# Linear attention: products by 128 queries with masked blocks, or by 32-column tiles of TensorE with 33 moving columns

**Profile.** One profiled execution on the slowest core, in us unless ns is written; L12 is line 12 of the kernel. 1 busy time (PEld: TensorE's weight loads), 2 busy tenths in 40 slices (PEclk: granted clock), 3 DMA queues, 4 the chain that ended last, 5 costly groups with the idle time before them and its releaser, 6 DMA issues. The chain is left out here.

```text
span 2983.0 us, 59565 instructions
## 1 busy us (share of the span) xinstructions
PE 2861.5 (96%) x19856; PEld 2404.5 (81%) x19856; DVE 1749.3 (59%) x3562; ACT 1385.2 (46%) x3699; POOL 1293.1 (43%) x1628
## 2 busy tenths in 40 slices
PE   8988999999999999999669999999999999999997
PEld 6867888888888888888558888888888888888875
DVE  3434444444444444444456777777777777777764
ACT  3322222222222222222156666666667667666662
POOL 3442111111111111111247677676676676676663
PEclk9998999999999999999879999999999999999998
DMA  4432111111111111110311111111011111111100
GB/s 139 129 114 75 43 43 37 39 42 42 42 42 42 42 42 42 42 42 32 98 35 46 33 46 56 45 48 52 32 51 50 45 53 47 32 56 45 45 29 22
DMA packets 78846, 151.99 MB, mean 51 GB/s; under 512 B 16656, under 2 KB 16656, under 8 KB 78256
## 3 DMA queue, kind: packets, MB, share of 16 engines
q1 hardware_dynamic: 78768, 150.98, 16.1%
HBM read 101.47 MB, written 49.48 MB: 51 GB/s over the span
## 5 line engine op out<-in xcount | busy, mean ns | idle before, releaser
L1251 ACT ACTIVATE stage<-b_sim,b_shift,b_q_inv 128x121 f32<-128x121 f32 x1024 | 449.7, 450 | 233.1 <-DVE b_shift L1431 231.3
L366 POOL TENSOR_TENSOR a_kv_prev<-a_kv_sum,a_own_head 128x264 f32<-128x264 f32 x96 | 70.9, 758 | 698.8 <-DVE a_kv_sum L469 465.3
L1132 POOL TENSOR_TENSOR stage<-stage,b_inv 128x484 f32<-128x484 f32 x256 | 255.5, 998 | 167.6 <-DVE b_inv L1440 167.6
L574 PE MATMUL a_attb<-a_v_own,a_att 128*128 128x132 f32 x2048 | 264.4, 276 | 0.0
L574 PEld LDWEIGHTS a_attb<-a_v_own,a_att 128*128 128x128 f32 x2048 | 247.6, 190 | 1.3
L189 PE MATMUL b_proj<-b_wo_hi,b_ot_hi 128*128 128x512 f32 x512 | 214.9, 420 | 0.0
L189 PE MATMUL b_proj<-b_wq_hi,b_xt_hi 128*128 128x512 f32 x512 | 213.8, 418 | 0.0
L1251 ACT ACTIVATION_READ_ACCUMULATOR stage<-b_sim,b_shift,b_q_inv 128x1 f32 x1024 | 203.6, 199 | 0.0
L189 PE MATMUL b_proj<-b_wq_lo,b_xt_hi 128*128 128x512 f32 x512 | 202.9, 396 | 0.0
L189 PE MATMUL b_proj<-b_wq_hi,b_xt_lo 128*128 128x512 f32 x512 | 202.8, 396 | 0.0
L189 PE MATMUL b_proj<-b_wo_hi,b_ot_lo 128*128 128x512 f32 x512 | 202.3, 395 | 0.0
(11 more groups left out here) (199 smaller groups left out, 7702.1 us busy)
## 6 DMA issues: line engine op xcount, KB each, us to landing
a_x_in<-in_x SPq DMA_DIRECT2D x64, 256.0 KB, 2.6
a_x_res<-in_x SPq DMA_DIRECT2D x64, 256.0 KB, 2.6
x_scratch<-a_x_out SPq DMA_DIRECT2D x64, 256.0 KB, 2.0
b_x_in<-x_scratch SPq DMA_DIRECT2D x64, 256.0 KB, 2.6
b_x_res<-x_scratch SPq DMA_DIRECT2D x64, 256.0 KB, 2.7
out<-b_y_out SPq DMA_DIRECT2D x64, 256.0 KB, 2.0
keys_scratch<-c_kt SPq DMA_DIRECT2D x16, 488.0 KB, 6.2
b_kt_stage<-keys_scratch SPq DMA_DIRECT2D x16, 488.0 KB, 3.9
```

What stands on the lines that cost most here:

```text
L366: pool.tensor_tensor(kv_prev[:, 2 * j:2 * j + 2].rearrange("p g (h c) -> p g h c", h=HG), kv_sum[:, j].rearrange("p g (h c) -> p g h c", h ...
L574: last = pe.matmul(out, att[:, h, g, :], v_block(t.pair, g, h), start=(h == 0 and t.chunk == 0), stop=(h == HG - 1))
L1132: pool.tensor_tensor(prob[:, t.pair, heads, 0:KEYS], prob[:, t.pair, heads, 0:KEYS], inv[:, t.pair, heads].unsqueeze(2).broadcast_to([P, 4 ...
L1251: act.activation(prob[:, t.pair, n, 0:KEYS], sim.bank(t, f"sim{g}")[:, (n - 4 * g) * KPAD:(n - 4 * g) * KPAD + KEYS], ACT.Exp, bias=shift[ ...
```

**Starting point.**

| | before |
|---|---|
| median of 3 runs | 2985.15 us (2981.95 to 2987.29) |
| the profiled execution: time, span | 2984.8 us, 2983.0 us |
| TensorE matmul busy, share of the span | 2861.5 us, 96% |
| TensorE weight load busy | 2404.5 us, 81% |
| VectorE, ScalarE, GpSimd busy | 59%, 46%, 43% |
| granted TensorE clock, mean | 0.982 of full |
| matmuls of line 574 (numerators): records, busy, mean | 2048, 264.4 us, 276 ns |

**Reference program.**

```python
phi_q = jax.nn.elu(split_heads(q)) + 1.0        # B, H, N chunks of 128, 128, D = 32
phi_k = jax.nn.elu(split_heads(k)) + 1.0
kv = jnp.einsum('bhncd,bhnce->bhnde', phi_k, vh)
zk = phi_k.sum(axis=3)
S_prev, Z_prev = ...                            # sums of kv and zk over the earlier chunks
A = jnp.where(tril, jnp.einsum('bhncd,bhnsd->bhncs', phi_q, phi_k), 0.0)
num = jnp.einsum('bhncs,bhnse->bhnce', A, vh) + jnp.einsum('bhncd,bhnde->bhnce', phi_q, S_prev)
den = A.sum(-1) + jnp.einsum('bhncd,bhnd->bhnc', phi_q, Z_prev) + EPS
y = num / den[..., None]
```

**Modification.** The array is used as four column tiles, each writing 32 PSUM partitions. For every group and head the numerators become four matmuls, each of 32 queries (the stationary operand, 128 x 32) against the head's own 33 columns. The product with the carried sum is also cut into four by queries, with its 132 moving columns kept. Each head's key-value sum is one matmul of 32 features by 33 columns, written to that head's 32 partitions. `v_own` holds 33 columns for each head and no zeros. The sums in PSUM and SBUF are 33 columns wide for each group instead of 132, and GpSimd spreads them into the blocks with the `own_head` mask.

```diff
@@ -226,11 +226,11 @@
         phi_k = sb("a_phi_k", [P, 4, E])
 
 
-        v_own = sb("a_v_own", [P, 2, GROUPS * HG * (GV + DV)])
+        v_own = sb("a_v_own", [P, 2, GROUPS, HG, DV])
         phi_qt = sb("a_phi_qt", [P, 2, GROUPS, P])
         phi_kt = sb("a_phi_kt", [P, GROUPS, P])
         att = sb("a_att", [P, HG, GROUPS, P])
-        kv_sum = sb("a_kv_sum", [P, 2, GROUPS // 2, GV])
+        kv_sum = sb("a_kv_sum", [P, 2, GROUPS // 2, DV])
         kv_prev = sb("a_kv_prev", [P, GROUPS, GV])
         den = sb("a_den", [P, HEADS])
         den_inv = sb("a_den_inv", [P, HEADS])
@@ -251,7 +251,7 @@
         res_loaded = [sem(f"a_res_loaded{i}") for i in range(2)]
         stored = [sem(f"a_stored{i}") for i in range(2)]
         consts_loaded, next_w_loaded = sem("a_consts_loaded"), sem("a_next_w_loaded")
-        ident_done, consts_done, zeros_done = sem("a_ident_done"), sem("a_consts_done"), sem("a_zeros_done")
+        ident_done, consts_done, ones_done = sem("a_ident_done"), sem("a_consts_done"), sem("a_ones_done")
         stats_done, moments_done, var_done, rstd_done, xn_done = sem("a_stats_done"), sem("a_moments_done"), sem("a_var_done"), sem("a_rstd_done"), sem("a_xn_done")
         xt_hi_done, xt_lo_done = sem("a_xt_hi_done"), sem("a_xt_lo_done")
         neg_done, expo_done, phi_done, v_done = sem("a_neg_done"), sem("a_expo_done"), sem("a_phi_done"), sem("a_v_done")
@@ -272,14 +272,6 @@
         def kv_items(t):
 
             return t.batch(6, min(2 * t.chunk + 2, 6))
-
-        def v_diag(buf, g):
-
-            return v_own[:, buf, :].rearrange("p (g h c) -> p g h c", g=GROUPS, h=HG)[:, g, :, 0:DV]
-
-        def v_block(buf, g, h):
-            at = g * HG * (GV + DV) + h * GV
-            return v_own[:, buf, at:at + GV]
 
         block = ctx.enter_context(nc.Block())
 
@@ -345,10 +337,7 @@
                     pool.wait_ge(var_done, t.count(1, 1))
                     pool.tensor_tensor(rstd[:, p], var_eps[:, p], half[:], ALU.pow).then_inc(rstd_done, 1)
                 if s.base is None and s.off == 1:
-                    pool.memset(v_own[:], 0.0).then_inc(zeros_done, 1)
-                    pool.wait_ge(zeros_done, 1)
-
-                    pool.memset(v_own[:, :, :].rearrange("p t (a c) -> p (t a) c", c=GV + DV)[:, :, D1:DV], 1.0).then_inc(zeros_done, 1)
+                    pool.memset(v_own[:].rearrange("p t g h c -> p (t g h) c")[:, :, D1:DV], 1.0).then_inc(ones_done, 1)
                 t = s - LW
                 if t.exists():
                     pool.wait_ge(res_loaded[t.pair], t.halves(16, 16))
@@ -364,7 +353,7 @@
 
                         pool.wait_ge(num_full, t.count(2, j + 1))
                         pool.tensor_tensor(kv_prev[:, 2 * j:2 * j + 2].rearrange("p g (h c) -> p g h c", h=HG),
-                                           kv_sum[:, j].rearrange("p g (h c) -> p g h c", h=HG),
+                                           kv_sum[:, j].unsqueeze(2).broadcast_to([P, 2, HG, DV]),
                                            own_head[:].unsqueeze(1).broadcast_to([P, 2, HG, DV]),
                                            ALU.mult).then_inc(kv_prev_done, 1)
 
@@ -416,9 +405,9 @@
                 t = s - LQ
                 if t.exists():
                     act.wait_ge(proj.full, proj.filled(t, "v"))
-                    own = v_own[:, t.pair, :].rearrange("p (a c) -> p a c", c=GV + DV)[:, :, 0:D1]
+                    own = v_own[:, t.pair].rearrange("p g h c -> p (g h) c")[:, :, 0:D1]
                     if not t.after(1):
-                        act.wait_ge(zeros_done, 2)
+                        act.wait_ge(ones_done, 1)
                     if t.after(2):
                         act.wait_ge(num_full, t.count(2, -2))
                         act.wait_ge(kv_full, kv_items(t - 2))
@@ -459,7 +448,7 @@
                 if not t.exists() or t.chunk == TILES_PER_BATCH - 1:
                     return
                 dve.wait_ge(kv_full, t.batch(6, 2 * t.chunk + j + 1))
-                bank = kv_banks[j][:, 0:2 * GV].rearrange("p (g c) -> p g c", g=2)
+                bank = kv_banks[j][:, 0:2 * DV].rearrange("p (g c) -> p g c", g=2)
                 if t.chunk == 0:
                     if t.after(4):
                         dve.wait_ge(kv_prev_done, t.batch(6, j - 1))
@@ -566,13 +555,18 @@
                 bank = num_banks[j]
                 pe.wait_ge(att_done, t.count(HG, HG))
                 for g in (2 * j, 2 * j + 1):
-                    out = bank[:, (g - 2 * j) * GV:(g - 2 * j + 1) * GV]
+                    at = (g - 2 * j) * GV
                     if t.chunk > 0:
                         pe.wait_ge(kv_prev_done, t.batch(6, 2 * (t.chunk - 1) + j + 1))
-                        pe.matmul(out, phi_qt[:, t.pair, g, :], kv_prev[:, g, :], start=True, stop=False)
+                        for c in range(P // D1):
+                            queries = slice(D1 * c, D1 * (c + 1))
+                            pe.matmul(bank[queries, at:at + GV], phi_qt[:, t.pair, g, queries], kv_prev[:, g, :],
+                                      start=True, stop=False, tile_position=(0, D1 * c))
                     for h in range(HG):
-                        last = pe.matmul(out, att[:, h, g, :], v_block(t.pair, g, h),
-                                         start=(h == 0 and t.chunk == 0), stop=(h == HG - 1))
+                        for c in range(P // D1):
+                            queries = slice(D1 * c, D1 * (c + 1))
+                            last = pe.matmul(bank[queries, at + h * DV:at + (h + 1) * DV], att[:, h, g, queries], v_own[:, t.pair, g, h, :],
+                                             start=(t.chunk == 0), stop=(t.chunk == 0 or h == HG - 1), tile_position=(0, D1 * c))
                 last.then_inc(num_full, 1)
 
             def key_values(t, j):
@@ -580,8 +574,10 @@
                 if t.chunk == TILES_PER_BATCH - 1:
                     return
                 for g in (2 * j, 2 * j + 1):
-                    last = pe.matmul(kv_banks[j][:, (g - 2 * j) * GV:(g - 2 * j + 1) * GV],
-                                     phi_k[:, t.off % 4, g * P:(g + 1) * P], v_diag(t.pair, g), start=True, stop=True)
+                    for h in range(HG):
+                        at = (g - 2 * j) * DV
+                        last = pe.matmul(kv_banks[j][D1 * h:D1 * (h + 1), at:at + DV], phi_k[:, t.off % 4, g * P + D1 * h:g * P + D1 * (h + 1)],
+                                         v_own[:, t.pair, g, h, :], start=True, stop=True, tile_position=(0, D1 * h))
                 last.then_inc(kv_full, 1)
 
             def step(s):
```

**Outcome.** New time over old: 0.9554, so faster.

| | before | after |
|---|---|---|
| median | 2985.82 us (4 runs) | 2853.48 us (4 runs, 2847.26 to 2853.74) |
| ratio | | 0.9554, 95% interval 0.9537 to 0.957 |
| span of the profiled execution | 2983.0 us | 2851.6 us |
| TensorE matmul records | 19856 | 28304 |
| packets of the instruction queue | 46 | 182 |

The kernel is 132 us, 4.5%, faster. From the page after: the engines' busy time, then the DMA queue that brings instructions.

What follows compares the result with a forecast made beforehand. TensorE was taken to bound linear attention; at 24 ns a pair, 0.5 us less per tile in the numerators and 0.12 us in 48 tiles' sums made some 35 us, giving 2950 us, between 2885 and 3030.

Steps and rivals of the forecast that it cites:

- TensorE as the bound: Linear attention: TensorE busy for all 1080 us at full clock, so time saved on it comes straight off the end.
- the shorter additions of VectorE and GpSimd are off the path: Linear attention: VectorE is busy half of the 1080 us; its and GpSimd's shorter additions were given no gain.
- The product with the carried sum would stay near 0.9 us a tile: Carried-sum product: 32 pairs instead of 8, as many moving columns, near 0.9 us if four column tiles run side by side.
- A small pair would cost 24 ns: Numerators and key-value sums: 24 ns per weight load and matmul, saving 0.5 us per tile and 0.12 us in 48 tiles.
- a bound from above: Row-tiled matmuls at about 26 ns were taken as the upper bound for one pair whose streaming no longer binds.
- the prediction's terms: Per tile: carried sum near 0.9 us, numerators 0.5 us under 3.6 us, key-value sums 0.12 us under 0.9 us.
- That TensorE's queue can't be fed at the pace of small pairs: Runs of 192 pairs: 30 ns each, 5.8 us where they took 5.4, kernel near 3010 us; chance of slower 0.30.

**Why the prediction missed the size.**

The forecast was faster, 2950 us, between 2885 and 3030; measured were 2853.48 us. The direction and the place were right, the gain was nearly four times as large: 132 us where 35 were forecast.

**The main cause.** Before, each matmul record of the numerators took 112 ns on the whole array, and two things each asked for that time: loading 128 stationary columns, and streaming 132 moving ones. The change cuts both at once, by four, and four tiles work side by side, so that a small pair (a weight load and its matmul) starts every 9 ns. The four pairs that replace a record take 36 ns together in place of 112. Four kernels show that neither cut is worth anything alone; in brackets is the kernel before, run beside each:

| | 132 moving columns | 33 moving columns |
|---|---|---|
| 128 queries stationary | 2985.8 us (before), a record 112 ns | 2977.0 us (2981.3), a record 111 ns |
| tiles of 32 queries | 3015.0 us (2981.3), a pair 29 ns | 2853.5 us (2985.8; the change), a pair 9 ns |

(The kernel of 2977.0 us also had the key-value sums of the change; the granted clock fell in eight of its tiles, which cost 12 us in 300 to 1250 us. The kernel of 3015.0 us also lost 11 us to pauses.) With tiles of 64 queries and 33 moving columns a pair took 29 ns, 58 ns within one of the two tiles, and the kernel 2859.9 us: the load's time goes with its stationary columns, and different tiles load at the same time. The Trainium skill, "TensorE: Matmul & The Clock Gate", section "LDWEIGHTS (loading the stationary operand)", says that a load of P columns takes P / 1.2 ns, whatever the rows. An estimate from that figure is 107 ns for 128 columns and 53 ns for 64. The traces agree within a tenth: 111 ns, and 58 ns for each of two tiles.

**TensorE as the bound: right.** It was said that time on TensorE comes straight off the end. It was busy for all of linear attention before, and with the key-value sums alone in tiles the step shrank by 0.36 us in 48 tiles and the kernel by 17 us. That the shorter additions of VectorE and GpSimd are off the path was right too: those 17 us leave nothing for them, and after the change TensorE waited for VectorE in 2.7 us of 950.

**The product with the carried sum would stay near 0.9 us a tile in column tiles: right as far as it went.** Its eight small matmul records take 0.22 to 0.25 us in each of the four groups, until the numerators behind them start. That they had to be in tiles was not seen. With the carried-sum product put back on the whole array, beside the numerators in tiles, a group took 0.81 us in place of 0.53, because each change between whole array and tiles costs 0.1 to 0.2 us. The numerators alone brought 64 us and the key-value sums alone 17 us. For the other 51 of the 132 us, having the carried sum in tiles too gives an estimate of (0.81 - 0.53) x 4 = 1.1 us a tile in 48 tiles, 54 us; the kernel that lacks the sums' part alone was not run.

**A small pair would cost 24 ns: the step that failed.** The 26 to 29 ns of the scores, which run in four row tiles, were taken as a bound from above. It was said that the array's own work might be all of it, and yet the estimate was put just under it. The scores load 128 stationary columns and stream 128 moving ones, and on the whole array either asks for about 110 ns: a quarter of that in four tiles is 28 ns. Which of the two set the scores' pace was not tried, but either leaves nothing of it to a fixed cost of a pair. By the same account 32 stationary and 33 moving columns need 7 ns, and 9 were measured. So a tile with carried and new sums takes 2.48 us for carried sum, numerators and key-value sums, where it took 5.42 us before and the prediction's terms add up to 0.9 + 3.1 + 0.77 = 4.8 us. The Trainium skill, "TensorEngine Tiling (Array Packing)", section "Instruction Overhead", speaks of about 60 cycles for each matmul, so that one of few columns takes as long as one of 60; at 2.4 GHz an estimate from that figure is 25 ns. As a pace of the stream the trace contradicts it, with a start every 9 ns; for the matmuls within one of the four tiles, 4 x 9 = 36 ns apart, it does not.

**That TensorE's queue can't be fed at the pace of small pairs: it was the strongest way to the other side, and it came in part.** It did not stretch each pair to 30 ns, but stopped TensorE twice in each turn of the loop, for about 1 us each time. In 950 us of linear attention the kernel before fetched 11 instruction packets, the change 137. The same stretch had 12 or 13 packets and no pause in the three other kernels whose loop body stayed short, and 66, 115 and 126 packets with pauses of 2, 11 and 20 us in those whose body was longer. The one with 66, the kernel before with a loop body of eight tiles in place of four, issues the same matmuls in the same order, and was 4 us slower. In the change TensorE is idle for 26.7 us of 950 us, 24 us of it in such pauses. Without the idle time the gain would be about 160 us, which is worked out and was not run. That the pauses grow with the pace at which a body is used up (2 us at 112 ns a record, 24 us with small pairs) is read from these kernels and not isolated, and which step of the fetch is late was not tried.

**What to carry to other kernels.**

In these kernels a stream of matmul records, each with its own weights, went at the pace of the slower of weight load and streaming: on the whole array a record took 112 ns with 132 moving columns and 111 ns with 33. Where the two are equal, cutting one gives nothing: cut both, or neither. Tiles of the array divide both when all four are in use, so small products per head are better as 32-column tiles with their own few columns than packed with zeros into wide ones; keep neighbouring matmuls in the same tiling, since each change of it cost 0.1 to 0.2 us. And count what the loop body holds: a body that has to be fetched in every turn shows in the packets of the instruction queue (66 for 11) before it shows much in the time (4 us).

**What the runs showed of the hardware that was not expected.**

- Four column tiles of 32 stationary columns start a matmul every 9 ns in a run; a change between whole array and tiles costs 0.1 to 0.2 us.
- The loop body was not fetched again in each turn with up to 784 pairs of load and matmul for TensorE (11 to 13 packets in 950 us), and was with 944 (126 packets). For these kernels the bound lies between.
- With 33 moving columns on the whole array TensorE showed no idle time, and yet the granted clock fell from 1.00 to 0.50 behind such numerators in the middle of linear attention, where the kernel before with 132 columns kept 1.00; one such step took 21.23 us in place of 18.14. It happened in 8 of the 16 tiles without a carried sum, whose numerators run without a 132-column product between them, and in no tile with one.
